# Edge groups of 2688 instead of 1408, a spill tile fetched by GpSimd, and node blocks visited one by one

**Profiler page.** The page is one execution under the profiler, slowest core; times in us unless marked ns, Lnnn a source line. Parts: engine busy times, 40 slices in busy tenths (PEclk is TensorE's granted clock), DMA queues, the critical chain, the costliest instruction groups (busy, mean ns, idle before and its releaser), DMA issues. The chain is left out here.

```text
span 11673.7 us, 312850 instructions
## 1 busy us (share of the span) xinstructions
PE 6711.7 (57%) x115490; PEld 5241.7 (45%) x115491; DVE 6155.7 (53%) x19853; ACT 2917.5 (25%) x4088; POOL 3090.0 (26%) x3175
## 2 busy tenths in 40 slices
PE   1332333333444444444456665888878888688886
PEld 1222222222333333333345554666666666566665
DVE  3333333344333333333378887666656666666666
ACT  1111111111111111111100001555435554355553
POOL 5666666642444444444400000000000000000000
PEclk9555555556555555555578777999879999789988
DMA  2122122211222222222224553111101111011111
GB/s 71 48 49 48 46 49 49 48 31 49 60 59 58 60 58 58 60 58 60 59 81 150 149 150 106 51 51 51 44 27 51 52 49 48 24 46 51 51 49 43
DMA packets 326510, 700.75 MB, mean 60 GB/s; under 512 B 90944, under 2 KB 116160, under 8 KB 324534
## 3 DMA queue, kind: packets, MB, share of 16 engines
q1 hardware_dynamic: 198166, 563.55, 15.7%
q0 software_dynamic: 100352, 102.96, 4.5%
q10 hardware_dynamic: 26656, 16.06, 0.4%
HBM read 601.25 MB, written 81.02 MB: 58 GB/s over the span
## 5 line engine op out<-in xcount | busy, mean ns | idle before, releaser
L529 POOL DMA_INDIRECT arena<-table,arena x3136 | 3082.3, 983 | 2559.3 <-DVE arena L662 1596.6
L682 PE MATMUL ps_all<-arena 128*128 128x65 bf16 (+1 forms) x18816 | 1462.2, 231 | 2814.5 <-issue 2518.4
L1241 PE MATMUL ps_all<-arena 128*128 128x192 bf16 x22650 | 2407.5, 256 | 191.0 <-DVE arena L1141 157.2
L682 PEld LDWEIGHTS ps_all<-arena 128*128 128x128 bf16 x18816 | 1082.4, 121 | 3139.0 <-issue 3126.5
L1141 DVE TENSOR_SCALAR arena<-lanes,arena 128x256 bf16<-128x256 bf16 x11325 | 2260.7, 281 | 68.3 <-DVE arena L1137 2.9
L1241 PEld LDWEIGHTS ps_all<-arena 128*128 128x128 bf16 x22650 | 1895.6, 101 | 588.9 <-issue 571.7
L1111 ACT CAST arena<-ps_all 128x960 bf16<-128x960 f32 x1728 | 1657.1, 959 | 1880.7 <-PE ps_all L1231 1880.7
L610 DVE TENSOR_TENSOR agg<-ps_all,agg 128x130 f32 (+1 forms) x392 | 114.0, 291 | 3222.8 <-remote 1852.8
L1231 PE MATMUL ps_all<-wide,arena 128*32 128x192 bf16 x42336 | 1365.7, 257 | 498.8 <-issue 436.4
L1231 PEld LDWEIGHTS ps_all<-wide,arena 128*32 128x32 fp8e4 x42336 | 838.8, 99 | 879.1 <-issue 878.3
L402 POOL MEMSET wide<- 128x384 bf16 x4 | 1.7, 418 | 4393.3 <-POOLq L1314 3142.5
(11 more groups left out here) (202 smaller groups left out, 4699.3 us busy)
## 6 DMA issues: line engine op xcount, KB each, us to landing
arena<-cells_d SPq DMA_DIRECT2D x432, 412.5 KB, 3.4
arena<-lows_d SPq DMA_DIRECT2D x144, 800.0 KB, 5.2
arena<-in_dst_rows SPq DMA_DIRECT2D x196, 512.0 KB
cells_d<-arena SPq DMA_DIRECT2D x144, 412.5 KB, 5.6
arena<-in_edge_attr SPq DMA_DIRECT2D x196, 256.0 KB
arena<-table,arena POOLq DMA_INDIRECT x3136
wide<-attr_d SPq DMA_DIRECT2D x588, 48.0 KB
attr_d<-arena ACTq DMA_DIRECT2D x49, 192.0 KB
```

What stands on the lines that cost most here:

```text
L529: nc.gpsimd.indirect_dma_start(rows_f[:, g % SLOTS, j, :], None, table, bass.IndirectOffsetOnAxis(ap=src[:, g * TILES + j:g * TILES + j + ...
L682: last = nc.tensor.matmul(ps_pair[r % 2][:, b * width:(b + 1) * width], onehot[r % 2][b][:, j, :], value[r][:, j, i, 0:width], start=(b == ...
L1241: last = nc.tensor.matmul(ps_pair[k][:, b * PARTS * D:(b + 1) * PARTS * D], hot[k][:, q, b * P:(b + 1) * P], rows[:, q, :], start=(q == 0 ...
```

**Old kernel.**

| what | value |
|---|---|
| median of three runs | 11673.12 us |
| the profiled execution, its own time | 11675.45 us |
| its span, first to last instruction | 11673.7 us |
| mean granted TensorE clock | 0.717 of full speed |
| cells_setup, its loop over groups | about 5972 to 7184 us |
| first, second, third cell pass | 7250.9 to 8651.4, 8733.9 to 10132.4, 10258.6 to 11644.4 us |
| TensorE and VectorE busy share over the span | 57% and 53% |

**Computes.**

```python
def _sage_layer(h, src, dst, W_self, W_neigh, b, n_nodes):
    msg = h[src]
    agg = jax.ops.segment_sum(msg, dst, num_segments=n_nodes)
    deg = jax.ops.segment_sum(jnp.ones((src.shape[0], 1), h.dtype), dst, num_segments=n_nodes)
    h_neigh = agg / jnp.maximum(deg, 1.0)
    return h @ W_self + h_neigh @ W_neigh + b
...
# the fourth layer, with self loops in row and col
msg = norm[:, None] * h[row]
agg = jax.ops.segment_sum(msg, col, num_segments=N)
```

**Patch.** Sizes first. A group has 21 x 128 = 2688 edges, so there are 75 groups. A cell now holds 27 edges on average and 49 at most, so some cells overflow their 32 slots. A group has 58 edges too many on average and 87 at most, counted from the inputs. Such edges get a spot in one more slot tile of 128 places, the 26th (`SLOTS_OF`). For that tile GpSimd fetches the source rows from DRAM (`table_b`, the bf16 parts, stored by `prepare_table`) with one indirect DMA per group. Their 75 x 96 words per partition need room, so `x` is saved to `x_d`, overwritten, and brought back. The few edges past 128 spots would go to `past_pass`, which no group of the inputs needs.

Visits become exact. A group visits just the blocks that its targets span, one at a time: the first always, a second if there is one, then further ones in a loop with branches, and the one-hot of a further pair is built only if there are more than two blocks. Counted from the inputs, the 75 groups visit 172 blocks: 15 groups have one, 28 two, 27 three and 5 four. The 32 groups with three or four build a second pair, so 107 pairs are built. Before, 144 groups made 151 pair visits of two blocks each.

In `cell_pass` the loop has two groups per iteration, `PICK` is 4, so there are 7 chunks (six of 16 matmuls, one of 2), and a chunk of the sum has 4 matmuls. In `cells_setup` the loop still has four groups per iteration. The counts of TensorE are in one PSUM buffer and no longer in two, and the mask and sum of lines 845 and 849 become a maximum: the edge's own cell is marked by adding 4096 to the triangle's diagonal.

```diff
-CELL_TILES = 11
+CELL_TILES = 21
-CELL_STEP = 6
-CELLS = -(-EDGES // CELL_EDGES // CELL_STEP) * CELL_STEP
+CELL_STEP = 2
+CELLS = -(-EDGES // CELL_EDGES)
+SLOTS_OF = SLOT_TILES + 1
-PICK = 5
+PICK = 4
...
# cells_setup, VectorE: new spill_slots(it, r)
+                        nc.vector.scalar_tensor_tensor(
+                            out=spot, in0=sums[(r + 1) % 2][:, at_over:at_over + CELL_TILES], scalar=1.0,
+                            in1=over_cap[r % 2], op0=ALU.add, op1=ALU.mult).then_inc(s_spot, 1)
...
+                        nc.vector.tensor_tensor(
+                            low_hot[r % 2], lanes[:, 0:CAP].unsqueeze(1).to_broadcast([P, CELL_TILES, CAP]),
+                            over(spot_low, CAP), ALU.is_equal)
...
# cells_setup, TensorE
+                            for b in range(4):
+                                for t in range(b * BANK_TILES, (b + 1) * BANK_TILES):
+                                    last = nc.tensor.matmul(
+                                        ps_sums[:, b * PAGES:(b + 1) * PAGES], same_b, cells[:, t, :],
...
+                            if within(it, r, 0, step):
+                                hold(pe, s_top, (g0 + r) * 2 + 2)
...
# cell_pass, GpSimd
+                    pool.wait_ge(*ready["parts"])
+                    pool.wait_ge(*ready["kept"])
...
+                    for g in range(CELLS):
+                        nc.gpsimd.indirect_dma_start(
+                            spill[:, g, :], None, table_b,
+                            bass.IndirectOffsetOnAxis(ap=spill_row[:, g:g + 1], axis=0)).then_inc(s_fetched[g % 4][0], 16)
+                        if g >= 3:
+                            fetched(g - 3)
...
# cell_pass, VectorE
+                        if there(it, r, 0):
+                            low, end, more, pairs = of[r]
+                            with dve.If(low + 2 < end):
+                                build(2, g, low + 2, s_place_more, pairs + (low + 2), s_hot_more)
...
+                        add_up(ps_first[r % 2], low, (more + low) + g, s_done)
+                        with dve.If(low + 1 < end):
+                            hold(dve, s_sum_more, more + (low + 1))
+                            add_up(ps_extra[0], low + 1, (more + low) + (g0 + (r + 1)), s_add_more)
                         with dve.If(low + 2 < end):
                             with dve.Fori(low + 2, end, 2) as w:
...
# cell_pass, TensorE
+                        with pe.If(low + 1 < end):
+                            hold(pe, s_add_more, more + (low + 2))
+                            segment(ps_extra[0], pairs_hot[k], 1, picked[k], rows_of, every).then_inc(s_sum_more, 1)
                         with pe.If(low + 2 < end):
                             with pe.Fori(low + 2, end, 2) as w:
-                                hold(pe, s_hot_more, more + w)
-                                add(k, picked[r % 3], range(SLOT_TILES)).then_inc(s_sum_more, 2)
+                                hold(pe, s_hot_more, pairs + w)
+                                hold(pe, s_add_more, more + w)
+                                segment(ps_extra[1], pairs_hot[2], 0, picked[k], rows_of, every).then_inc(s_sum_more, 1)
+                                with pe.If(w + 1 < end):
...
# order of the passes
-        prepare_table(norm="begun", parts_of=h, stored=None)
+        prepare_table(norm="begun", parts_of=h, stored="parts", keep=True)
...
-        cell_pass()
+        cell_pass(bring=True)
```

More of the change, by code:

```diff
@@ L881, in body @@
                         g0 = it * step
+                        if within(it, r, 0, step):
+                            hold(pe, s_over, g0 + (r + 1))
+                            hold(pe, s_summed, g0 + (r + 1))
+                            now = over_cap[r % 2]
+                            to = ps_sums[:, at_over:at_over + CELL_TILES]
+                            last = nc.tensor.matmul(to, upper_b, now, start=True, stop=False, skip_group_check=True)
+                            for t in range(CELL_TILES - 1):
+                                last = nc.tensor.matmul(
+                                    to[:, t + 1:], ones_b, now[:, t:t + 1].to_broadcast([P, CELL_TILES - 1 - t]),
+                                    start=False, stop=True, skip_group_check=True)
+                            if not within(it, r, 1, step):
+                                last.then_inc(s_sums, 1)
@@ L979, in _ @@
-                    link(nc.vector.tensor_tensor(words[:, :, 2], words[:, :, 2], twice, ALU.subtract))
-                    link(nc.vector.tensor_copy(words[:, :, 3], ps_words[0:HALF_CELLS, 2:4]))
-                    link(nc.vector.tensor_copy(total_word, ps_words[0:1, 4:5]))
+                    link(nc.vector.tensor_reduce(most, past.rearrange("p (g t) -> p g t", t=CELL_TILES), AX.X, ALU.max))
+                    dve.wait_ge(s_columns, 1)
+                    for i in range(2):
+                        link(nc.vector.scalar_tensor_tensor(out=columns[:, 2 + i:3 + i], in0=ps_before[:, i:i + 1], scalar=1.0,
+                                                            in1=columns[:, 0:1], op0=ALU.mult, op1=ALU.subtract))
@@ L1082, in one_more, with segment, reduce_visit, add_visit @@
                 return n
+            def segment(to, hot, half, rows, spill, tiles):
+                for q in tiles:
+                    last = nc.tensor.matmul(to, hot[:, q, half * P:(half + 1) * P],
+                                            rows[:, q, :] if q < SLOT_TILES else spill,
+                                            start=(q == 0), stop=True, skip_group_check=True)
+                return last
+            def reduce_visit(of):
+                return nc.vector.tensor_reduce(sums[:, 0:D], of.rearrange("p (i d) -> p d i", i=PARTS), AX.X, ALU.add)
+            def add_visit(w):
+                to = agg[:, bass.ds(w, 1), 0:D].rearrange("p o d -> p (o d)")
+                return nc.vector.tensor_tensor(to, sums[:, 0:D], to, ALU.add)
             with nc.Block() as block:
@@ L1296, in _ @@
+            past_pass()
+            s_back, back = again("s_x_back", 32 if bring else 0)
+            with nc.Block() as block:
+                @block.sync
+                def _(sp):
+                    if bring:
+                        for b in range(2):
+                            w = slice(b * (WINDOWS // 2), (b + 1) * (WINDOWS // 2))
+                            sp.dma_start(x[:, w, :], x_d[:, w, :]).then_inc(s_back, 16)
                 @block.gpsimd
```

662 lines of the change are left out of this document (388 added, 274 removed).

**Effect.** Change in run time: -8.0%.

| | median us | runs |
|---|---|---|
| before | 11671.4 | 4, 11655.3 to 11679.1 |
| after | 10733.8 | 4, 10724.8 to 10751.9 |

The ratio is 0.9200, interval 0.9184 to 0.9216: 937 us less. The forecast was 10415, so the change was faster, and gained about 320 us less than I reckoned. 10734 lies above the 10250 to 10700 that had a chance of 0.63. It is inside the wider range only thanks to room left for rivals that didn't happen. The profiled execution has a span of 10727.4 us.

A forecast was written before the change was run, and what follows sets the result against it. VectorE and TensorE were taken as tied within 2% in each group, the rest lost at the loop's turn. From 11675.45 us, - 1275 (passes) - 15 (setup) + 30 (transfers) = 10415 us; forecast 10250 to 10700, wider range 10180 to 10950.

The forecast's parts named there:

- rivals that didn't happen: Setup loop bound by TensorE, 10680, chance 0.12; less overhead than charged, 10180, 0.10; TensorE at 1.2 GHz, 11240, 0.10.
- forecast 2910: Three cell passes at 970 us each, 2910 us together, a gain of 1275 us.
- GpSimd's 75 fetches ... hidden, unless one takes over twelve times as long.: Cell passes: fetches of 0.983 us each, 74 us per pass, hidden while a group lasts 12.9 us.
- I take 0.2 for it on TensorE, off VectorE's path.: Turn of the cell loop: with 874 instructions in the body, TensorE's branch takes 0.2 us, off VectorE's path.
- 23 stalls per pass of 4.6 us and the slow chunks: Cell passes: TensorE's 23 stalls of 4.6 us per pass at the loop's turn, and slow chunks behind them, go.
- third rival: Every taken TensorE branch in the pass refetches: 122 stalls of about 8.3 us per pass, 12600 us in all; chance 0.04.
- VectorE's 887, with 13, 27 and 43 on top: One cell pass: VectorE 887 us, 13 to start, 27 for two-block ties, 43 for TensorE's lower clock; 970 us.
- The load near 0.94: Cell loop: the register load shrinks from 28 words to 12, at 0.057 us per further word, to 0.94 us.
- Setup loop, -15: Setup loop: 1197 us against 1212, minus 15, with groups 15 to 16 us apart and a branch over 4 us.
- Transfers, +30: Around the passes: waiting for stores, bringing `x` back and the separate `past_pass` add 30 us, bounds 15 and 90.
- The fold seldom waits for TensorE.: Cell passes: VectorE bounds, so its fold seldom waits for TensorE; the forecast is wrong if most groups wait.
- TensorE neither bounds: Rival: TensorE stays at 1.2 GHz and bounds the passes, 1245 us per pass, 11240 in all; chance 0.10.

The follow-up runs named there:

- e2: e1 with the fetch of group g issued only when TensorE has gathered group g - 4, so fetches are spread over the pass; ratio to before 0.9141.
- Run 6: The kernel with paced fetches, with six groups in a turn of the cell loop instead of two; ratio to before 0.9027.
- e5: e2 with VectorE's loops moved in its program by instructions that do nothing; 10367.6 us, ratio to before 0.8883.
- e1: The control: the changed kernel with a bitwise and on values waited for that are sums of words read from memory; 11013 us, ratio to before 0.9395.

**Why the prediction was right, and where it was wrong.**

In us, for the three passes together: forecast 2910, measured 3240. The difference is 330 = 288 + 170 - 128.

- **"GpSimd's 75 fetches ... hidden, unless one takes over twelve times as long."** This step failed (288 us). I compared GpSimd's time with the group's and never asked what an indirect transfer does to the others. The first addition of a pass comes 117.6, 118.6 and 126.3 us after its first load, in e2, where the fetches are spread, 22.3, 21.7 and 30.3: 288 us. The trace of before held the sign, in the edge passes: TensorE's matmuls by ones and threes between transfers of GpSimd, as in the rows of L548 above.
- **"I take 0.2 for it on TensorE, off VectorE's path."** This step failed too (170 us). TensorE's half is right (0.216). The wrong half is that I counted only TensorE's loop. VectorE's has 306 instructions and reloads in the first pass: 1072.3 us from first to last addition, against 901.7 and 902.6, so 170. The trace of before held this sign as well. At the turn of the earlier trace rows VectorE stood idle as long as TensorE did, and of the 5.23 us its register load explains 1.85. The second view has the packets of before's first pass: both engines loaded their loops again in each turn, and I gave the whole turn to TensorE.

```profile
7700.35 0.24 DVE L1137 TENSOR_SCALAR arena<-arena,first 128x25 f32<-128x25 f32 x1 [5.23 <-issue]
```
```profile
q8 instruction: 283, 4.64, 1.4%
q14 instruction: 142, 1.16, 0.3%
```

- **"23 stalls per pass of 4.6 us and the slow chunks."** They go, as foretold: TensorE's packets fall from 283 or 284 in a pass to 5 or 6. Run 6 puts their price near the 8.3 us a turn of my third rival (an estimate). It also shows that long turns would cost 54 us a pass here, so most of the gain of some 470 us a pass (1395 to 927 without the two failed steps) is the fewer groups.
- **VectorE's 887, with 13, 27 and 43 on top.** Passes 2 and 3 without their stall, and the first without its reload too, are 925, 924 and 933, less by 128 in all than 3 x 970. If the 887 and the 13 are right, 25 to 33 us a pass are left of the 70 charged for ties and clock. No run parts these terms. The clock is 0.89 and 0.91 outside the stalls.
- **The load near 0.94**: 0.852. The 57 ns for a further word are 49. By the 200 ns of the Trainium skill ("Runtime: NRT & Kernel Launch", Instruction fetch mechanics) it would be 2.4 us; the trace disagrees, for words that lie in SBUF (`sched`). The Trainium skill ("Runtime: NRT & Kernel Launch", Terms) describes such loads as coming from HBM, which none here does.
- **Setup loop, -15**: the first pass starts at 7234.7 against 7250.9, -16. Of these, 9 lie ahead of the setup, in code that the change leaves alone (the last fetch of the edge passes ends at 5845.3 against 5854.0), so the setup and what follows it gained 7. Groups are 15.6 us apart (5995.2 to 7146.4 for 74); its branch takes 3.66 us, a little under the 4 that I named.
- **Transfers, +30**: the two stretches between passes and the one behind the last are 83.4, 131.2 and 38.3 us, against 82.4, 126.3 and 29.3: +15. Of the last, 11.75 us are VectorE's wait for `x`, as foretold (12).
- **The fold seldom waits for TensorE.** 387 us in 516 folds, of which some 270 are the three stalls (82 in the first). Else it is 0.2 us a fold.

The rivals: TensorE neither bounds (744 us busy a pass) nor refetches at each branch. The sum was right in its largest part, the fewer groups and the turns. Two mechanisms that I had put at nothing cost 458 us, and charges that were too high gave 128 of them back, which was luck. With both mechanisms taken away (e5) the passes are 951, 943 and 953, against the 970 foretold. That kernel also carries the control's extra operations, which cost 10 us in e1's second pass.

**What to carry to other kernels.**

Don't let GpSimd issue indirect transfers back to back: put a wait on the consumer's progress between them, and search a trace for instructions that wait for nothing and come one by one at 0.7 us. Count the instructions of a loop on every engine, not only on the one that stalls now, and look at the instruction queue's packets per turn; where a loop nearly fits, its place in the program can decide. Compare variants by their stretches, since a change in one place moves all code behind it: the control's few register operations cost 191 us in one pass and -4 and 10 in the two others.

**What was not expected of the hardware.**

- 75 indirect transfers of 0.94 us, 0.3 us apart, hold TensorE, VectorE and ScalarE up for 95 us; at 32 rows each it is the same; paced it is 0; plain ones of GpSimd or SyncE 0. By what means is open. TensorE keeps its full speed for the first 4 to 8 us of a run, and then its instructions come singly.
- VectorE's loop of 306 instructions costs 4.6 us more per turn (170 / 37) when it lies across a fourth unit of 128. Another loop of it, with 319 instructions across 4 units, costs nothing more.
- Plain transfers for eight indirect ones per group take 3139 of the 7257 us away that lie ahead of the first cell pass: half as GpSimd's own time, half as TensorE's hold-up.
